# A selective-scan stage: the finished pair's output added between the two scans of the third turn, both skip products in one slot

**Profile.** One profiled execution on the slowest core, in us unless ns is written; L12 is line 12 of the kernel. 1 busy time (PEld: TensorE's weight loads), 2 busy tenths in 40 slices (PEclk: granted clock), 3 DMA queues, 4 the chain that ended last, 5 costly groups with the idle time before them and its releaser, 6 DMA issues. The chain is left out here.

```text
span 2223.2 us, 31002 instructions
## 1 busy us (share of the span) xinstructions
PE 1737.3 (78%) x11174; PEld 1189.5 (54%) x11174; DVE 1345.4 (61%) x2245; ACT 1142.1 (51%) x2432; POOL 705.5 (32%) x553
## 2 busy tenths in 40 slices
PE   3869999794999984585999999922599996956388
PEld 1446666553666653353777777721244554745366
DVE  5389888727988988744554455366666665241432
ACT  3689878657987862132334443311466664420133
POOL 0057766503876760000000000100265662320014
PEclk9969999996999996696999999855799997978679
DMA  3013222100322321000000000000000000000000
GB/s 124 7 42 97 90 77 83 56 6 28 97 85 80 90 67 75 0 1 0 1 2 1 1 2 1 1 0 1 0 1 1 1 1 1 1 2 9 3 1 14
DMA packets 24410, 64.15 MB, mean 29 GB/s; under 512 B 5957, under 2 KB 7237, under 8 KB 23621
## 3 DMA queue, kind: packets, MB, share of 16 engines
q1 hardware_dynamic: 24261, 62.19, 9.0%
HBM read 59.88 MB, written 1.53 MB: 28 GB/s over the span
## 5 line engine op out<-in xcount | busy, mean ns | idle before, releaser
L825 DVE TENSOR_TENSOR_SCAN hidden<-keep,add_ps 128x746 f32<-128x746 f32 x256 | 429.9, 1699 | 45.4 <-PE add_ps L708 35.8
L789 ACT ACTIVATE keep<-steps,decay 128x744 f32<-128x744 f32 x256 | 232.5, 909 | 68.2 <-DVE hidden L825 64.8
L865 POOL TENSOR_TENSOR flipped<-hidden,c_all 128x746 f32<-128x746 f32 x126 | 205.8, 1638 | 72.3 <-DVE hidden L825 64.8
L1539 DVE TENSOR_REDUCE f_tops<-f_s_ps 128x1 f32<-128x256 f32 (+2 forms) x384 | 135.0, 413 | 139.2 <-PE f_s_ps L1373 139.0
L1510 ACT ACTIVATE f_probs<-f_r_ps 128x746 f32<-128x746 f32 (+2 forms) x192 | 109.4, 580 | 191.8 <-PE f_r_ps L1432 191.8
L1877 POOL TENSOR_SCALAR a_probs<-a_probs,a_inverse 128x373 f32<-128x373 f32 (+1 forms) x128 | 161.3, 1273 | 109.9 <-DVE a_inverse L2036 109.9
L778 ACT ACTIVATE scaled<-drive,b_turned 128x256 f32<-128x256 f32 (+1 forms) x384 | 189.4, 493 | 10.2 <-PE add_ps L708 9.6
L708 PEld LDWEIGHTS add_ps<-early_weights,scaled 128*128 128x128 f32 (+1 forms) x1152 | 146.2, 147 | 83.1 <-issue 52.7
L734 PE MATMUL y_ps<-flipped,early_weights 128*128 128x512 f32 (+3 forms) x512 | 186.7, 490 | 3.7 <-POOL flipped L865 1.5
L708 PE MATMUL add_ps<-early_weights,scaled 128*128 128x128 f32 (+1 forms) x1152 | 172.6, 279 | 20.4 <-DVE add_ps L814 13.5
L780 ACT ACTIVATE scaled<-drive,b_turned 128x128 f32<-128x128 f32 (+1 forms) x384 | 148.3, 386 | 0.0
(11 more groups left out here) (391 smaller groups left out, 3622.0 us busy)
## 6 DMA issues: line engine op xcount, KB each, us to landing
c_all<-bc_rows SPq DMA_DIRECT2D x128, 373.0 KB, 3.4
late_weights<-w SPq DMA_DIRECT2D x1, 4026.5 KB, 13.8
early_weights<-w SPq DMA_DIRECT2D x1, 2165.5 KB, 18.0
rows<-r SPq DMA_DIRECT2D x1, 1624.0 KB, 11.8
x_sb<-x SPq DMA_DIRECT2D x1, 1544.0 KB, 6.5
sel_f<-sel SPq DMA_DIRECT2D x1, 1024.0 KB, 13.5
a_in_line<-a_o SPq DMA_DIRECT2D x64, 11.7 KB
bc_rows<-low SPq DMA_DIRECT2D x16, 46.6 KB, 1.5
```

Source lines behind the costliest of these rows:

```text
L789: act.activation(both(keep[h])[:, :, 1:T], of_pair(steps, h, c)[:, :, 1:T], ACT.Exp, scale=decay[:, 1, h * NS + n:h * NS + n + 1]).then_in ...
L825: dve.tensor_tensor_scan(hidden[h], keep[h], add_ps[:, h, first:first + wide], 0.0, ALU.mult, ALU.add).then_inc(hidden_ready, 1)
L865: pool.tensor_tensor(seen[u % 8], hidden[h], c_all[g % 2], ALU.mult).then_inc(seen_ready, 1)
L1539: dve.tensor_reduce(tops[g][0:m, qt, col:col + 1], s_ps[0:m, slot(k), 0:w], AX.X, ALU.max, negate=True).then_inc(s_drained, 1)
```

**Starting point.**

| what | before |
|---|---|
| time, median of 3 runs | 2225.8 us (2224.08 to 2226.31) |
| the profiled execution's own time | 2225.01 us |
| its span in the profile | 2223.2 us |
| mean granted TensorE clock | 0.875 of full speed |
| PE (TensorE) busy | 1737.3 us, 78% |
| DVE (VectorE) busy | 1345.4 us, 61% |
| ACT (ScalarE) busy | 1142.1 us, 51% |
| POOL (GpSimd) busy | 705.5 us, 32% |
| the scans, L825, 256 of them | 429.9 us busy, 45.4 us idle before them |
| addition to mix, L837, 8 of them | 12.6 us idle before them |

**Reference program.**

```python
def selective_scan(u, dt, A, Bm, Cm, Dp):
    dA = jnp.exp(dt[..., None] * A)
    dBu = (dt * u)[..., None] * Bm[:, :, None, :]

    def step(h, inp):
        dA_t, dBu_t, C_t = inp
        h = dA_t * h + dBu_t
        return (h, jnp.einsum('bdn,bn->bd', h, C_t))
    ...
    return ys.swapaxes(0, 1) + u * Dp

y = selective_scan(u, dt, A, Bm, Cm, Dp)
y = y * silu(gate)
h = h + jnp.einsum('btd,hd->bth', y, outproj_w)
```

**Change tried.** VectorE adds the finished pair's output after the first scan of turn 2 and no longer before it. TensorE does both skip products of a pair after `place(g + 1, 0)` in that turn; before, the first of them was done ahead of it for every pair but the first.

```diff
                             if n == 1 and c > 0:
                                 output(c - 1, 0)
-                            if n == 2 and c > 0:
-                                skips(c, 0)
                             if u < min(2 * g, open_to):
                                 sums(u)
                                 u += 1
...
                             if n == (2 if c > 0 else 0):
-                                if c == 0:
-                                    skips(c, 0)
+                                skips(c, 0)
                                 skips(c, 1)
                                 open_to = units * (c + 1)
...
                             inputs(g)
+                            recurrence(g, 0)
                             if c > 0 and n == 2:
                                 add_output(c - 1)
-                            recurrence(g, 0)
                             recurrence(g, 1)
```

**Predicted.** It took TensorE to set the pace at the crossings: 2.1 us lost at three fast ones, 0.8 us won at three slow ones, about 1 us more beside 2225.8 us. It predicted 2226.5 us, range 2221.5 to 2231 us.

**Outcome.** About level: a run takes 0.29% more time than it did.

The changed kernel takes 2231.79 us (median of 7 executions, 2227.26 to 2233.45) against 2225.48 us of the kernel before beside it (7 executions, 2222.38 to 2227.12). The ratio is 1.0029, with a 95% interval of 1.0017 to 1.004: 6.3 us slower, and clear of noise. One of the seven executions, at 2227.26 us, took only 1.8 us more than the median before; its mean granted TensorE clock was 0.875, that of the other six 0.870 to 0.873. The profiled execution took 2232.3 us with a span of 2230.5 us, 7.3 us above the span before. The lines of scans and decays have moved up by three in the listing (L825 is now L822).

A forecast was written before the change was run, and what follows sets the result against it.

The forecast's parts named there:

- At a slow crossing VectorE only arrives earlier at a wait that TensorE sets.: Slow crossings: the first scan moved ahead of the addition gains VectorE nothing; TensorE saves its gap, 0.2 to 0.3 us.
- 0.2 to 0.3 for TensorE's gap ahead of the skip products: Slow crossing: TensorE, with the same work in another order, saves its 0.27 us wait for mix, 0.2 to 0.3 us.
- At a fast crossing the skip products had filled TensorE's wait for the scan; moved away, it leaves about 1.0 us idle.: Fast crossing: TensorE has nothing from 218.47 us until placing starts near 219.45 us, 1.0 us of new idle time.
- That costs 0.7 us a pair.: Fast crossing: against the earlier gap of 0.19 us, TensorE finishes this slot 0.6 to 0.8 us later.
- The sum: three crossings lose, three win, about 1 us in all.: All six crossings, half of each kind: 3 x 0.7 = 2.1 us lost, 3 x 0.25 = 0.8 us won.
- a way to a slower outcome: Slower case: new idle time also lets one crossing fall to the slow pace, where a skip costs 1.25 us more.
- The forecast's 2231 us for the slow side: Six fast crossings lose 0.7 us each, 4.2 us, and one falls, 1.25 us; slower by over 0.2%: chance 0.13.

**Why the prediction was wrong.**

The changed kernel took 2231.8 us where 2226.5 us was predicted, just outside the range of 2221.5 to 2231 us. The main cause of the loss is TensorE's granted clock, by when the work comes and not by how the changed turn is ordered. (A crossing is the step from one pair of sequences to the next; there are three in each layer. It is called fast where TensorE keeps full clock behind it, and slow where the clock falls to half.) The new order adds 0.47 us to a pair that is entered at full clock and stays there. In the second layer that one small shift, at the crossing to the second pair, makes the crossing to the last pair fall from 2.4 to 1.2 GHz, and its pair takes 69.8 us for 67.3. One stage later, where nothing was changed, the same 368 matmuls take 96.1 us for 92.8 at a clock of 0.85 for 0.89. With the change made at the second layer's first crossing alone the kernel took 2234.9 us, ratio 1.0044 (1.0032 to 1.0055), and the untouched last crossing lost its clock. With the change at the five other places it took 2226.6 us, ratio 1.0011 (0.9999 to 1.0022), and that crossing kept its clock in the profile; two of its twelve executions still took 2237 us, so the shift moves the odds and isn't the only way to the loss.

Point by point:

- *At a slow crossing VectorE only arrives earlier at a wait that TensorE sets.* Right. Its wait ahead of the addition went from 2.78 to 0.70 us, its next wait for TensorE from 2.44 to 3.84 us, and the pair gained 0.05 to 0.09 us. The prediction had 0.2 to 0.3 for TensorE's gap ahead of the skip products. The gap of 0.27 us did go, but less than half of it reached the pair's time; what took the rest stays open.
- *At a fast crossing the skip products had filled TensorE's wait for the scan; moved away, it leaves about 1.0 us idle.* Right: 0.93 us. With part of the skip products put back into that hole, and VectorE's new order kept, the pairs took 69.15 and 68.99 us for 70.03 and 69.86.
- *That costs 0.7 us a pair.* It cost 0.47 us; eight skip instructions in a row take 2.68 us, where twice four had taken 1.52 and 1.43, and this gives 0.27 us back.
- *The sum: three crossings lose, three win, about 1 us in all.* This is the step that failed. Three crossings were entered and left at full clock before and three fell, as it assumed, and the direct part was near, 0.7 us without the last crossing. But the sum took each crossing's pace as given, left out the stages behind the recurrence, and 5.8 of the 7.3 us between the two profiled executions are a change of pace (2.5 and 3.3 us). The prediction saw a fall of the clock only as a way to a slower outcome, put it down to the new idle time at the crossing that falls, and priced it at 1.25 us for one skip product; a fallen crossing cost its pair 2.5 us, and the untouched stage behind lost 3.3 us more. The runs show otherwise: with the change at the last crossing alone, idle time and all, the clock stayed and the time was unchanged, 2225.1 us, ratio 1.0 (0.999 to 1.001); with the change everywhere but there, the clock fell there and the time was 2235.6 us. The forecast's 2231 us for the slow side lies near the measured time by luck: it was added up from six losses of 0.7 us and one skip, of which the runs show neither the number nor the price.

How a shift of a few tenths can do this is read from the clock's records. While VectorE gates the finished pair (it multiplies the pair's sums by the gates), TensorE idles 2.1 to 2.4 us at every crossing, and 2.24 to 2.27 us at the second layer's crossing to the last pair, in all eight kernels that were profiled (before, changed, and six with other edits). In these profiles the last crossing stayed at full clock where the gating began 60.28 to 60.38 us after the last rise of the clock, and fell where it began 60.55 to 61.42 us after it. The Trainium skill, in "TensorE: Matmul & The Clock Gate", section "What's actually happening", says that the window of the activity monitor behind the clock is free-running and doesn't reset when the kernel starts, so that the point of the transition depends on where the first matmul lands in it. By that rule the same idle time may or may not cost the clock, and the traces agree: 2.27 us kept it before, 2.26 us lost it in the changed kernel, and 2.42 us kept it in both at the crossing to the second pair of the second layer. A shift to the other side can lose it too: with TensorE's hole filled, the second pair of that layer took 0.4 us less than before, and the last crossing fell in the profile all the same.

The 3.3 us in the later stage go with the last crossing. In the four profiles in which that crossing fell the stage began 3.3 to 5.4 us later than before and took 96.1 to 96.5 us; in the two kernels that had the change at some crossings and kept the clock there, it took 92.7 and 92.8 us, as before. What stays open is whether the later start is the whole reason. With only a delay of 4.1 us put ahead of it, and the recurrence unchanged, the profiled execution lost 4.9 us there at a clock of 0.81, but the median of seven rose by only 1.6 us above the delay. So a later start can cause such a loss; that it does in each execution of the changed kernel isn't shown. Nor did any run put a bare delay into the recurrence: that the shift alone, and nothing else of the new order, brings the last crossing down is inferred from when the gating came. And each kernel was profiled once, so what the clock did in the other executions is known only by their times and mean clocks.

**What to carry to other kernels.**

Where the granted clock of an engine rises and falls within a kernel, as TensorE's does here, a change near break-even has two prices: the local one, which the rows give, and the change of pace that a shift of a few tenths of a microsecond can set off far behind it, here some 140 us. Before crediting or blaming an order, compare the granted clock stage by stage, and take a stage whose instructions are untouched as the control. And work of the busy engine that fills its wait for another engine is worth keeping there, even when the other looks the more idle one: taking it away cost 0.47 us in a pair that ran at full clock, and filling the hole with other parts of it won 0.9 us back there.

**What the runs showed of the hardware.**

- The same wait of TensorE, 2.27 and 2.26 us in the same place of the same code, kept the clock in one kernel and lost it in the other. A crossing that fell took 2.5 us longer (69.88 for 67.34 us).
- A step of 0.17 us in when the gating came after the last rise of the clock (60.38 to 60.55 us) lay between the last crossings that kept it and those that lost it, in eight profiles. At the crossings to a second pair it was kept at 62.89 to 63.80 us and lost at 64.54 us.
- TensorE's idle time during the gating was 2.42 us at a crossing that kept the clock and 2.06 us at one that lost it, the latter in the kernel with only a delay added behind the Mamba layers.
- The times of one kernel can fall into two groups: with TensorE's hole filled by part of the skip products, ten executions lay at 2226.4 to 2226.9 us with a mean granted clock of 0.873 and at 2234.9 to 2239.9 us with 0.866 to 0.869, with nothing between. Where the second group lost its clock was read in one profile only.
- An untouched stage followed the clock of the crossing ahead of it: 96.1 to 96.5 us in the four profiles in which the last crossing fell, 92.7 to 92.8 us in the three in which it kept its clock and no delay was put in between.
- Eight matmul instructions of one product in a row took 2.68 us, and in two groups of four 1.52 + 1.43 us.
